# One kernel of two transformer layers: the first expert stage's down products in two halves, and the rotary passage ordered by halves with own queries

## The chip, the cores and the metric

The kernel runs as one program on the 8 NeuronCores of one Trainium2 chip. Nothing is exchanged between cores. The metric is the device time in microseconds of the slowest core. A batch of four sequences of 512 tokens (width 256) is shared by pairs of cores: both cores of a pair compute layer 0 for all 512 tokens, and in layer 1 each computes the keys and values of all tokens but the queries, and all that follows, for two of the four tiles of 128 tokens that are its own (`OWN`: tiles 0 and 3, or 1 and 2).

## What is computed

The reference, cut to what matters here:

```python
x = x + L0_attn(layernorm(x))            # chunked gated linear attention, 8 heads
x = x + L0_ffn(layernorm(x))             # 8 experts, F = 256, all computed, weighted per token
x = x + L1_attn(layernorm(x))            # this one:
    xn = rms_norm(x, rms_w)
    q, k, v = xn @ wq + bq, xn @ wk + bk, xn @ wv + bv     # 16 heads of 16
    q, k = apply_rope(q), apply_rope(k)
    probs = softmax(causal(q @ k.T / 4))
    return (probs @ v) @ wo + bo + residual
x = x + L1_ffn(layernorm(x))             # 16 routed experts (top 4) and a shared one, F = 176
```

Everything is float32. A large product is made as three f32r matmuls (`mm3`, L69 to L73): high by high, high by low, low by high, where the high part is the rounded value and the low part what is left.

## The kernel before

Five engines run hand-ordered programs that meet at semaphores. The stages are linear attention, experts 0 (`experts` with `tiles` = 4), rotary attention, experts 1 (`tiles` = 2).

**Expert stages.** The hidden width is cut in chunks of 128: 16 in experts 0 (`CH0`), 25 in experts 1. A chunk's weights (gate, up, down: 128 x 768) come through a ring of 8 slots (`WeightStream`, L124): SyncE loads `raw`, ScalarE rounds it to `hi` (L158), GpSimd makes `lo` (L164). For each chunk TensorE makes gate and up (`up`, 12 matmuls of 512 columns in experts 0, with xT moving), ScalarE the silu (L664), VectorE the gated product (L744), then the product with the routing weights (L778, into one PSUM bank in experts 0), ScalarE h_hi (L685), VectorE h_lo (L768), and TensorE the down product (`down`, L810: for each tile 3 matmuls of 256 columns, which gather in PSUM over all chunks). `ahead` = 4 chunks of up products run in front of h. h has `HB` = 3 buffers. In the loop of TensorE stand up(c+4) and down(c-1); the last up product is followed by six down products (chunks 10 to 15). In VectorE's round c stand h_lo of c-1, the scaled h of c, and the gated product of c+3; in ScalarE's h_hi of c, a rounding of the ring (`rounded`), the silu of c+4.

**From experts 0 to the rotary attention.** VectorE adds the experts' sum to x (`added`, L785 to L790) in two parts, both behind the semaphore `used` of the last chunk. Each half of the tokens then goes through statistics (L1203, L1207), variance (L1212, L1213), ScalarE's logarithm and exponential (L1115, L1117), three small steps (L1218 to L1220), the scaled x (L1222), transposes on TensorE (L1371), the high part on ScalarE (L1122) and the low part on VectorE (L1228). TensorE then projects keys (two banks, even and odd lanes), queries (all 512 tokens, two banks) and values (8 by 3 matmuls of 256 columns). VectorE turns them by the angles: products with cosine and sine (L1249), sum (L1255, L1261), the own queries picked by a table that is zero elsewhere and a sum over each slot's two tiles (L1263), low parts (L1258, L1265), with ScalarE's high parts (L1127, L1129) between. TensorE spreads keys and queries over lanes for four heads at a time (`stacked`, L1409, L1410), ScalarE and VectorE write them (L1133, L1140, L1272), VectorE adds the value bias (L1330), and the scores (L1433) with their maxima on VectorE (L1282) begin. `keep_clock` (L76 to L80) issues bf16 matmuls of 512 columns whose result nobody reads, where TensorE waits.

**GpSimd** splits the rotary weights (L115, L117, L1600) after low(7) and ahead of low(8), and makes the low parts of chunks 16 to 19 in six pieces at the end of experts 0, those of 20 to 23 within the rotary attention (`NEXT` = 4); there it also makes the residual and the low parts of the heads' outputs (L1097).

## Time and profile before

| | |
|---|---|
| median of 3 runs (lowest to highest) | 252.34 us (251.43 to 252.51) |
| the profiled execution | 252.16 us |
| its span, core 1, the slowest | 250.0 us (cores: 247.7 to 250.0) |
| busy: TensorE, VectorE, ScalarE, GpSimd | 230.7, 160.8, 126.5, 117.6 us |
| experts 0 until the last up product, in the timeline | up to 110.56 us |
| last down products and the rotary passage | 110.56 to 141.11 us |
| rotary attention's loops | to about 184 us |
| experts 1 | to 250 us |

Busy time of TensorE counts matmuls that overlap with their drain and the fillers of `keep_clock` too (80 matmuls on L80, 20.2 us), so its 92% is not a measure of useful work. The timeline's entries give the start, the length and, in brackets, how long the engine had been idle and what ended that.

### The profile page before, as it was taken

What the parts mean: (1) busy time and instruction counts of PE and PEld (TensorE: products, weight loads), DVE (VectorE), ACT (ScalarE), POOL (GpSimd) and SP (SyncE); (2) the same over time, 40 slices, a digit from 0 to 9 for tenths busy, and PEclk for the clock granted to TensorE, in tenths of its full rate; (3) what the DMA queues carried; (4) which work ended last, traced back from release to release, by engine and by line L of the source; (5) the groups of instructions that cost most, each with busy time, mean ns of one, the idle gap of its engine ahead of it and who ended that gap; (6) DMA issues with size and microseconds to landing.
All of it is one profiled execution on the core that took longest, in us unless ns stands there. A gap on an engine that the chain in (4) does not pass through costs nothing.

```text
span 250.0 us, 4614 instructions; the slowest of 8 cores (247.7 to 250.0 us)
## 1 busy us (share of the span) xinstructions
PE 230.7 (92%) x1650; PEld 185.0 (74%) x1650; DVE 160.8 (64%) x439; ACT 126.5 (51%) x251; POOL 117.6 (47%) x137
## 2 busy tenths in 40 slices
PE   7798998699999999999899999998978989999994
PEld 2587865487788888898579445564746989999983
DVE  2779777749673635356778778883385976555572
ACT  2579863243444444425351347757624547666341
POOL 7319860200997353549400358405331259998200
PEclk9799999799999999999999999999999999999998
DMA  5889000880023242427600000000029704660001
GB/s 144 265 275 305 30 3 0 272 243 3 0 63 126 67 126 66 127 63 185 195 0 0 0 3 1 0 4 1 3 67 260 242 1 125 185 191 9 3 0 42
DMA packets 10166, 23.07 MB, mean 92 GB/s; under 512 B 2080, under 2 KB 3616, under 8 KB 10016
## 3 DMA queue, kind: packets, MB, share of 16 engines
q1 hardware_dynamic: 10144, 22.79, 30.6%
q8 instruction: 13, 0.21, 0.3%
q14 instruction: 9, 0.07, 0.1%
HBM read 22.52 MB, written 0.26 MB: 91 GB/s over the span
## 4 chain that ended last, share of the span: by engine, by line
PE 71%; DVE 16%; ACT 5%; issue 3%; DMA 2%; POOL 1%; SPq 1%; DVEq 0%; ACTq 0%
PE psum L71 17%; PE psum L73 16%; PE psum L72 16%; PE psum L80 4%; PE psum L1433 3%; DMA con<-in_con 2%; PE psum L1471 2%; PE psum L1457 2%; DVE psum L1282 2%; PE psum L527 2%; DVE x_h_lo L768 1%; PE psum L1460 1%; DVE psum L778 1%; ACT a_q_stack L1140 1%; DVE x_xhat L715 1%
## 5 line engine op out<-in xcount | busy, mean ns | idle before, releaser
L164 POOL TENSOR_TENSOR ring_lo<-ring_raw,ring_hi 128x128 fp32r<-128x128 f32 (+2 forms) x96 | 83.1, 899 | 61.5 <-ACT ring_hi L158 27.8
L71 PE MATMUL psum<-x_xT_hi,ring_hi 128*128 128x256 f32 (+1 forms) x166 | 54.6, 329 | 0.8 <-POOL ring_lo L164 0.7
L72 PE MATMUL psum<-x_xT_lo,ring_hi 128*128 128x256 f32 (+1 forms) x166 | 53.8, 324 | 0.0
L73 PE MATMUL psum<-x_xT_hi,ring_lo 128*128 128x256 f32 (+1 forms) x166 | 53.8, 324 | 0.0
L744 DVE TENSOR_TENSOR x_gat<-psum,x_sil 128x256 f32<-128x256 f32 (+1 forms) x41 | 21.6, 528 | 36.2 <-PE psum L73 35.2
L664 ACT ACTIVATE x_sil<-psum 128x256 f32<-128x256 f32 (+1 forms) x41 | 19.0, 469 | 37.7 <-PE psum L73 37.7
L158 ACT ACTIVATE ring_hi<-ring_raw 128x768 fp32r<-128x768 f32 x41 | 33.9, 846 | 6.4 <-DMA ring_raw<-in_f 6.4
L71 PEld LDWEIGHTS psum<-x_xT_hi,ring_hi 128*128 128x128 f32 x166 | 31.5, 190 | 3.6 <-POOL ring_lo L164 0.9
L73 PEld LDWEIGHTS psum<-x_xT_hi,ring_lo 128*128 128x128 f32 x166 | 31.5, 190 | 2.8
L71 PE MATMUL psum<-ring_hi,x_h_hi 128*128 128x256 f32 x114 | 32.5, 285 | 0.8 <-DVE x_h_lo L768 0.7
L72 PEld LDWEIGHTS psum<-x_xT_lo,ring_hi 128*128 128x128 f32 x166 | 31.5, 190 | 2.2
L72 PE MATMUL psum<-ring_lo,x_h_hi 128*128 128x256 f32 x114 | 31.9, 280 | 0.0
L73 PE MATMUL psum<-ring_hi,x_h_lo 128*128 128x256 f32 x114 | 31.8, 279 | 0.0
L778 DVE TENSOR_TENSOR psum<-psum,x_gat 128x256 f32<-128x256 f32 (+1 forms) x38 | 20.5, 540 | 4.8 <-PE psum L871 2.9
L685 ACT ACTIVATE x_h_hi<-psum 128x256 fp32r<-128x256 f32 (+1 forms) x38 | 18.0, 474 | 10.2 <-DVE psum L778 10.2
L71 PEld LDWEIGHTS psum<-ring_hi,x_h_hi 128*128 128x128 f32 x114 | 21.4, 188 | 2.2 <-DVE x_h_lo L768 1.4
L72 PEld LDWEIGHTS psum<-ring_lo,x_h_hi 128*128 128x128 f32 x114 | 21.4, 188 | 0.5
L768 DVE TENSOR_TENSOR x_h_lo<-psum,x_h_hi 128x256 fp32r<-128x256 f32 (+1 forms) x38 | 20.1, 529 | 2.4 <-ACT x_h_hi L685 2.0
L73 PEld LDWEIGHTS psum<-ring_hi,x_h_lo 128*128 128x128 f32 x114 | 21.4, 188 | 0.0
L80 PE MATMUL psum<-conb 128*128 128x512 bf16 x80 | 20.2, 379 | 0.8 <-DVE x L790 0.8
L1282 DVE CUSTOM_DVE_ANT_0 psum<-psum,conb 128x512 f32<-128x512 f32 (+1 forms) x32 | 17.3, 579 | 2.3 <-PE psum L1433 2.3
L1152 ACT ACTIVATE a_prob<-psum 128x512 f32<-128x512 f32 x24 | 14.3, 599 | 8.0 <-PE psum L1460 7.8
(308 smaller groups left out, 404.9 us busy)
## 6 DMA issues: line engine op xcount, KB each, us to landing
ring_raw<-in_f SPq DMA_DIRECT2D x41, 384.0 KB, 4.0
l_rope<-in_rope SPq DMA_DIRECT2D x1, 1092.5 KB, 9.8
l_w_raw<-in_w SPq DMA_DIRECT2D x1, 768.0 KB, 4.3
con<-in_con SPq DMA_DIRECT2D x1, 528.5 KB, 8.1
x<-in_x SPq DMA_DIRECT2D x2, 256.0 KB, 3.4
a_w_raw<-in_w SPq DMA_DIRECT2D x1, 512.0 KB, 7.7
l_sel_raw<-in_stack SPq DMA_DIRECT2D x1, 512.0 KB, 5.9
l_wo_raw<-in_wo SPq DMA_DIRECT2D x1, 512.0 KB, 7.4
```

The lines of the kernel that those rows point to most:

```text
L71: pe.matmul(out, w_hi, x_hi, start=first, stop=False, skip_group_check=True)
L72: pe.matmul(out, w_hi, x_lo, start=False, stop=False, skip_group_check=True)
L73: return pe.matmul(out, w_lo, x_hi, start=False, stop=last, skip_group_check=True)
L80: pe.matmul(unread, left, right, start=True, stop=True, skip_group_check=True)
L158: act.activation(self.of(c).hi[:, :], self.of(c).raw[:, :], ACT.Copy).then_inc(self.s["high"], 1)
L164: last = pool.tensor_tensor(self.of(c).lo[:, part], self.of(c).raw[:, part], self.of(c).hi[:, part].bitcast(f32), ALU.subtract)
L664: act.activation(sil[c % DEEP][:, :], gate_at(c), ACT.Silu).then_inc(s["silu"], 1)
L685: act.activation(h_hi[c % HB][:, :], h_of(c), ACT.Copy).then_inc(s["h_hi"], 1)
L744: dve.tensor_tensor(gat[c % NG][:, :], up_at(c), sil[c % DEEP][:, :], ALU.mult).then_inc(s["gated"], 1)
L768: dve.tensor_tensor(h_lo[c % HB][:, :], h_of(c), h_hi[c % HB][:, :].bitcast(f32), ALU.subtract).then_inc(s["h_lo"], 1)
L778: dve.tensor_tensor(h_of(c), weights, gat[c % NG][:, :], ALU.mult).then_inc(s["scaled"], 1)
L1282: last = dve.tensor_tensor_reduce(score, score, later, 1.0, -BIG, ALU.add, ALU.max, mx[:, slot, h:h + 1])
```

## The change

- **Experts 0.** TensorE leaves out down products in its loop after chunk 9. At the end it runs the six last chunks for the tiles 0 and 1, signals `half`, and then the same chunks for the tiles 2 and 3, with `used` at each. The addition of part 0 waits on `half`. h gets 6 buffers, and `paired` sets silu and gated products of later chunks one, then two rounds of h later, so that h of a chunk is made sooner. The ring's roundings follow.
- **Norms of the expert stages.** Five groups of fillers stand ahead of the transposes of half 0 in both, where three did. In experts 1 the small root steps run once for both halves.
- **Rotary passage.** VectorE normalises half 0 before it adds part 1. Keys are projected, turned and split by halves. The queries are made for the own tiles alone: the weights carry two copies of the query columns, one of which is zero on a given core, and for each slot both candidate tiles are multiplied and summed, in matmuls of 128 columns (48 of them). The value bias comes in through two matmuls with one row of weights per tile, ScalarE copies the values, and the values' matmuls stand between the scores. The first group's queries are stacked twice, in two banks, for ScalarE and VectorE. VectorE spreads its heads in one instruction.
- **Ring.** `NEXT` is 2: high and low parts of chunks 18 and 19 are made in the rotary attention. GpSimd's split of the rotary weights handles 1024 instead of 768 columns, with the low part of chunk 8 between its two parts. The table of angles is shorter by 512 columns, the weights longer by 256 x 2.

The diff, cut to its core (the counts of semaphores, the host's tables and the allocation of buffers follow from it):

```diff
-NEXT = 4
+NEXT = 2
+LASTS = 6
+
+
+def paired(c):
+
+    return c + (0 if c < 4 else 1 if c < 7 else 2)
...
-    NG, HB = ahead, 3
+    NG, HB, lasts = (ahead, LASTS, LASTS) if tiles == NT else (ahead, 3, 1)
...
-            if c + ahead < chunks:
-                gate(c + ahead)
+            for at in range(ahead, chunks):
+                if beside_h(at - ahead) == c:
+                    gate(at)
...
         moments(0)
         if by_half:
-            roots(0)
+            roots(0, tiles_of(0))
             add_second(dve, 1)
             moments(1)
+            normalised(0)
+            roots(1, tiles_of(1))
         else:
             add_second(dve, 1)
-            roots(0)
-        normalised(0)
-        if not by_half:
             moments(1)
-        roots(1)
+            roots(1, slice(0, tiles))
+            normalised(0)
         normalised(1)
...
             if c >= 1 and HW > 1:
                 low(c - 1)
-            if c + ahead - 1 < chunks:
-                gated(c + ahead - 1)
+            if c == 0:
+                gated(ahead - 1)
+            for at in range(ahead, chunks):
+                if beside_h(at - ahead) + 1 == c:
+                    gated(at)
...
-        dve.wait_ge(stream.s["used"], first_chunk + chunks)
+        if part < parts - 1:
+            dve.wait_ge(s["half"], 1)
+        else:
+            dve.wait_ge(stream.s["used"], first_chunk + chunks)
         dve.tensor_tensor(xp, xp, psum[:, part * size:(part + 1) * size], ALU.add).then_inc(done, 1)
...
-        for f in range(2):
-            for step in ("stats", "var_eps", "rstd0"):
-                pe.wait_ge(s[step], f + 1)
-                if f == 0 or not by_half:
-                    keep_clock(pe, bank(5), *spare)
-            if f == 1 and by_half:
-                keep_clock(pe, bank(5), *spare, 1)
-            transposed(f)
+        steps = [(step, f, 2) for f in range(2) for step in ("stats", "var_eps", "rstd0")]
+        for step, f, times in steps[:5]:
+            pe.wait_ge(s[step], f + 1)
+            keep_clock(pe, bank(5), *spare, times)
+        transposed(0)
+        pe.wait_ge(s["rstd0"], 2)
+        keep_clock(pe, bank(5), *spare, 1)
+        transposed(1)
...
-            if c >= 1:
-                down(c - 1)
-        down(chunks - 1)
+            if 1 <= c <= chunks - lasts:
+                down(c - 1, range(tiles)).then_inc(stream.s["used"], 1)
+        for c in range(chunks - lasts, chunks):
+            last = down(c, range(HT))
+        last.then_inc(s["half"], 1)
+        for c in range(chunks - lasts, chunks):
+            down(c, range(HT, tiles)).then_inc(stream.s["used"], 1)
...
         pool.wait_ge(s["parts"], TOPS)
         residual()
-        pool.wait_ge(s["parts"], 2 * TOPS)
         stream.low(pool, CH0 + NEXT, 6)
         stream.low(pool, CH0 + NEXT + 1, 6)
+        pool.wait_ge(s["parts"], 2 * TOPS)
+        stream.low(pool, CH0 + NEXT + 2, 6)
+        stream.low(pool, CH0 + NEXT + 3, 6)
         low(0)
         pool.wait_ge(s["parts"], NST * TOPS)
-        stream.low(pool, CH0 + NEXT + 2, 6)
+        stream.low(pool, CH0 + NEXT + 4, 6)
         low(1)
         low(2)
-        stream.low(pool, CH0 + NEXT + 3, 6)
+        stream.low(pool, CH0 + NEXT + 5, 6)
...
-        for c in range(CH0 + NEXT, CH0 + RING - 2):
+
+        def keys_high(f):
+            act.wait_ge(s["k_rot"], f + 1)
+            act.activation(krot_hi[:, of(f)], krot[:, of(f)], ACT.Copy).then_inc(s["k_hi"], 1)
...
+        keys_high(0)
+        for c in range(CH0 + NEXT, CH0 + RING - 3):
             stream.high(act, c)
-        act.wait_ge(s["k_rot"], 1)
-        act.activation(krot_hi[:, :], krot[:, :], ACT.Copy).then_inc(s["rot_hi"], 1)
+        keys_high(1)
+        stream.high(act, CH0 + RING - 3)
...
         k_stacked(0)
         q_stacked(0)
+        values(0)
         k_stacked(1)
         q_stacked(1)
+        values(1)
...
         add_experts(dve, 0, 2, s["x_in"])
         moments(0)
+        normalised(0)
         add_experts(dve, 1, 2, s["x_in"])
-        normalised(0)
         moments(1)
...
         dve.wait_ge(ready["small"], 48)
         rest(0)
-
-        for i in range(HT):
-            dve.tensor_scalar(xhat[:, i, :], x[:, i, :], mv[:, i, 0:1], roots[:, 0, i:i + 1], ALU.subtract, ALU.mult)
+        normalised(1)
+        keys_turned(0)
         rest(1)
-        for i in range(HT, NT):
-            last = dve.tensor_scalar(xhat[:, i, :], x[:, i, :], mv[:, i, 0:1], roots[:, 0, i:i + 1], ALU.subtract, ALU.mult)
-        last.then_inc(s["xhat"], 1)
-
-        def angled(name, m, out, products, bias, table):
-            dve.wait_ge(s[f"{name}_psum"], m + 1)
-            dve.scalar_tensor_tensor(products[m][:, :], bank(out + m), cols[:, bias + m:bias + m + 1], rope[:, table + m * T:table + (m + 1) * T],
-                                     ALU.add, ALU.mult).then_inc(s[f"{name}_prod"], 1)
-
-        for m in range(2):
-            angled("k", m, 2, (ka, kb), 2, R_KC)
-        dve.wait_ge(s["k_prod"], 2)
-        dve.tensor_tensor(krot[:, :], ka[:, :], kb[:, :], ALU.add).then_inc(s["k_rot"], 1)
-        angled("q", 0, 4, (qa, qb), 0, R_QC)
-        dve.wait_ge(s["rot_hi"], 1)
-        dve.tensor_tensor(krot_lo[:, :], krot[:, :], krot_hi[:, :].bitcast(f32), ALU.subtract).then_inc(s["rot_lo"], 1)
-        angled("q", 1, 4, (qa, qb), 0, R_QC)
+        keys_low(0)
+        centred(0)
+        centred(1)
+        keys_turned(1)
+        query_product(0)
+        keys_low(1)
+        query_product(1)
         dve.wait_ge(s["q_prod"], 2)
-        step(dve.tensor_tensor(qa[:, :], qa[:, :], qb[:, :], ALU.add))
-        by_slot = qa[:, :].rearrange("p (s j t) -> p s j t", s=NS, j=per_slot)
-        dve.tensor_tensor(qrot[:, :].rearrange("p (s t) -> p s t", s=NS), by_slot[:, :, 0, :], by_slot[:, :, 1, :], ALU.add).then_inc(s["q_rot"], 1)
-        dve.wait_ge(s["rot_hi"], 2)
+        dve.tensor_tensor(qrot[:, :], qa[:, :], qb[:, :], ALU.add).then_inc(s["q_rot"], 1)
+        centred(2)
+        dve.wait_ge(s["q_hi"], 1)
         dve.tensor_tensor(qrot_lo[:, :], qrot[:, :], qrot_hi[:, :].bitcast(f32), ALU.subtract).then_inc(s["rot_lo"], 1)
+        centred(3).then_inc(s["xhat"], 1)
...
-            last.then_inc(s["qs_dve"], 1)
+            heads = HPT - on_act(t)
+            dve.tensor_tensor(q_stack[t % 3][:, on_act(t):, :], q_bank(t)[:, 0:TQ].unsqueeze(1).broadcast_to([P, heads, TQ]),
+                              rope[:, R_HEAD + on_act(t):R_HEAD + HPT].unsqueeze(2).broadcast_to([P, heads, TQ]), ALU.mult).then_inc(s["qs_dve"], 1)
...
+        def keys_of(f):
+            for m in range(2):
+                project(bank(2 + m), W1KA + m * P, of(f)).then_inc(s["k_psum"], 1)
+
+        def queries_of(slot, m):
+            for o, tiles in enumerate(OWN):
+                for k in range(KC):
+                    col = W1Q[o] + m * P
+                    last = mm3(pe, bank(4 + m)[:, slot * P:(slot + 1) * P], w.hi[:, k, col:col + P], w.lo[:, k, col:col + P],
+                               own_hi[k][:, tiles[slot], :], own_lo[k][:, tiles[slot], :], (o, k) == (0, 0), (o, k) == (len(OWN) - 1, KC - 1))
+            return last
...
+        transposed(0)
+        keep_clock(pe, misc, *spare, 2)
+        for step in ("stats", "var_eps"):
+            pe.wait_ge(s[step], 2)
             keep_clock(pe, misc, *spare, 2)
         pe.wait_ge(ready["w"], 1)
         pe.wait_ge(s["xT_lo"], 1)
-        project(bank(2), W1KA, of(0))
-        project(bank(3), W1KA + P, of(0))
-        project(bank(4), W1QA, of(0))
+        keys_of(0)
+        transposed(1)
+        queries_of(0, 0)
+        queries_of(0, 1)
         pe.wait_ge(s["xT_lo"], 2)
+        pe.wait_ge(s["k_prod"], 2)
+        keys_of(1)
         for m in range(2):
-            project(bank(2 + m), W1KA + m * P, of(1)).then_inc(s["k_psum"], 1)
-        project(bank(4), W1QA, of(1)).then_inc(s["q_psum"], 1)
-        project(bank(5), W1QA + P, slice(0, T)).then_inc(s["q_psum"], 1)
-        for i in range(NT):
-            for k in range(KC):
-                tt = slice(i * P, (i + 1) * P)
-                last = mm3(pe, v_bank(i // 2)[:, (i % 2) * D:(i % 2 + 1) * D], xT_hi[:, k, tt], xT_lo[:, k, tt],
-                           w.hi[:, k, W1V:W1V + D], w.lo[:, k, W1V:W1V + D], k == 0, k == KC - 1)
-            if i % 2:
+            queries_of(1, m).then_inc(s["q_psum"], 1)
+
+        def values(i, ks=range(KC)):
+            out, tt = v_bank(i // 2)[:, (i % 2) * D:(i % 2 + 1) * D], slice(i * P, (i + 1) * P)
+            if 0 in ks:
+                pe.matmul(out, ones[:, :], bv_hi[:, :], start=True, stop=False, skip_group_check=True)
...
+        pe.wait_ge(ready["bv"], 1)
+        values(0)
         pe.wait_ge(ready["sel"], 1)
-        pe.wait_ge(s["rot_lo"], 1)
-        keep_clock(pe, bank(3), *spare, 4)
         pe.wait_ge(s["rot_lo"], 2)
         keys_stacked(0)
+        pe.wait_ge(s["rot_lo"], 3)
         queries_stacked(0)
-        keep_clock(pe, bank(3), *spare, 3)
-        pe.wait_ge(s["ks"], 1)
-        keep_clock(pe, bank(3), *spare, 3)
-        pe.wait_ge(s["qs_dve"], 1)
-        keep_clock(pe, bank(3), *spare, 2)
+        values(1)
         for m in range(NU):
             scores(0, m)
-            if m >= 1:
-                keep_clock(pe, bank(4), *spare, 2)
             if m == 1:
+                values(2, (0,))
+            elif m == 2:
                 keys_stacked(1)
-            if m == 3:
+            elif m == 3:
+                values(2, (1,))
                 queries_stacked(1)
+            elif m == 4:
+                keep_clock(pe, bank(4), *spare, 1)
+        values(3)
...
-                                       {c - (5 if c < CH0 else 4): c for c in range(RING, CH0 + NEXT)}, 4)
...
-                split_rotary_weights(pool)
-                for c in range(RING, CH0):
+                split_rotary_weights[0](pool)
+                stream.low(pool, RING)
+                split_rotary_weights[1](pool)
+                for c in range(RING + 1, CH0):
...
+    w1 = [by_rows(np.concatenate([queries if own == tiles else np.zeros_like(queries) for own in OWN] + [even(k), odd(k), a["L1_attn_wv"]], 1))
+          for tiles in OWN]
```

## Rows read from the trace of the kernel before

**Rows 1.** Spans of the cores and their granted TensorE clock

```profile
core 1: 250.0 us, clock 0.983
...
core 6: 247.7 us, clock 1.000
```

**Rows 2.** Timeline of TensorE, 108 to 141 us: start, length, what, [idle before]

```profile
110.56 0.28 PE L71 MATMUL psum<-ring_hi,x_h_hi 128*128 128x256 f32 x1
...
111.96 0.28 PE L71 MATMUL psum<-ring_hi,x_h_hi 128*128 128x256 f32 x1
...
118.59 0.39 PE L71 MATMUL psum<-ring_hi,x_h_hi 128*128 128x256 f32 x1 [0.49 <-DVE x_h_lo L768]
...
121.11 3.55 PE L80 MATMUL psum<-conb 128*128 128x512 bf16 x15 [0.78 <-DVE x L790]
124.50 0.60 PE L1371 MATMUL psum<-con,a_xr 128*128 128x128 f32 x4
...
128.64 0.47 PE L71 MATMUL psum<-a_xT_hi,l_w_hi 128*128 128x256 f32 x1
```

**Rows 3.** Timeline of VectorE, 104 to 155 us

```profile
110.75 0.69 DVE L744 TENSOR_TENSOR x_gat<-psum,x_sil 128x512 f32<-128x512 f32 x1 [2.11 <-PE psum L73]
...
117.84 0.69 DVE L768 TENSOR_TENSOR x_h_lo<-psum,x_h_hi 128x512 fp32r<-128x512 f32 x1 [0.67 <-ACT x_h_hi L685]
120.36 0.69 DVE L790 TENSOR_TENSOR x<-x,psum 128x512 f32<-128x512 f32 x1 [1.83 <-PE psum L73]
...
122.24 0.16 DVE L1213 TENSOR_SCALAR a_ve<-a_mv 128x2 f32<-128x2 f32 x1
...
123.51 0.73 DVE L1222 TENSOR_SCALAR a_xr<-x,a_mv,a_roots 128x256 f32<-128x256 f32 x2
...
129.47 0.88 DVE L1228 SCALAR_TENSOR_TENSOR a_xT_lo<-psum,l_cols,a_xT_hi 128x256 fp32r<-128x256 f32 x2 [0.73 <-ACT a_xT_hi L1122]
...
137.76 0.43 DVE L1265 TENSOR_TENSOR a_qrot_lo<-a_qrot,a_qrot_hi 128x256 fp32r<-128x256 f32 x1 [0.48 <-ACT a_qrot_hi L1129]
```

**Rows 4.** Timeline of TensorE, 140 to 152 us

```profile
141.11 0.73 PE L1433 MATMUL psum<-a_k_stack,a_q_stack 128*128 128x512 f32 x2
```

**Rows 5.** Groups by line and form: operation, shapes, count, busy us, mean ns

```profile
L71 PEld LDWEIGHTS psum<-x_xT_hi,ring_hi 128*128 128x128 f32 x166 | 31.5, 190 | 3.6 <-POOL ring_lo L164 0.9 <-issue 0.2
...
L1471 PEld LDWEIGHTS psum<-a_prob,l_vs 128*32 128x32 f32 x144 | 3.7, 109 | 2.5 <-ACT a_prob L1152 0.9 <-issue 0.2
```

**Rows 6.** Timeline of TensorE, 178 to 207 us, the router's products

```profile
188.81 0.22 PE L831 MATMUL psum<-x_xT_hi,e_router 128*32 128x128 f32 x1
188.87 0.22 PE L831 MATMUL psum<-x_xT_lo,e_router 128*32 128x128 f32 x1
```

**Rows 7.** Busy engines, PEclk, DMA: cores 1 and 6; core 1's TensorE

```profile
48.00:50.00 2.00, 2.00 (x11) 1.73 (x10) 1.08 (x3) 0.60 (x1) 0.84 (x1) 0.50 1.01 316
...
48.00:50.00 2.00, 2.00 (x18) 1.75 (x16) 0.69 (x3) 0.59 (x1) 0.15 (x1) 1.00 1.03 317
...
50.01 0.41 PE L831 MATMUL psum<-x_xT_hi,e_router 128*16 128x256 f32 x1
50.23 0.41 PE L831 MATMUL psum<-x_xT_lo,e_router 128*16 128x256 f32 x1
```

**Rows 8.** Timelines of GpSimd (L117), ScalarE (L158), and GpSimd again

```profile
67.23 3.52 POOL L117 TENSOR_TENSOR l_w_lo<-l_w_raw,l_w_hi 128x1536 fp32r<-128x1536 f32 x1
...
77.19 0.85 ACT L158 ACTIVATE ring_hi<-ring_raw 128x768 fp32r<-128x768 f32 x1 [0.34 <-DMA ring_raw<-in_f]
...
170.70 0.73 POOL L1097 TENSOR_TENSOR a_o_lo<-a_o_t,a_o_hi 128x256 fp32r<-128x256 f32 x1 [11.73 <-ACT a_o_hi L1164]
```

**Rows 9.** Timeline of VectorE, 178 to 207 us

```profile
184.55 0.42 DVE L1364 TENSOR_TENSOR xo<-xo,psum 128x256 f32<-128x256 f32 x1
...
186.00 0.42 DVE L697 BATCH_NORM_STATS2 x_st<-xo 128x6 f32<-128x256 f32 x1
...
189.28 0.42 DVE L720 TENSOR_TENSOR x_xT_lo<-psum,x_xT_hi 128x256 fp32r<-128x256 f32 x1 [0.61 <-ACT x_xT_hi L656]
```

107 lines of the change are left out of this document (61 added, 46 removed).

## Prediction

> **What bounds the kernel now.** I read the spans of the cores first: core 1 is the slowest with 250.0 us, core 6 the fastest with 247.7 [rows 1]. The profiled execution took 252.16 us, so 2.16 us lie around the span; the median of the three runs shown is 252.34 us, and the sum below is made against 252.16 us and then raised by the 0.2 us between the two. The chain of work that ended last runs through TensorE for most of the span: its two dense stages of experts are TensorE throughput, one chunk of down products after the other without a gap (12 matmuls from 110.56 to 111.96, so 0.117 us each) [rows 2], and the change adds and removes little there. What can be won lies between them. So I read the stretch from the end of the first expert stage to the first score of the rotary attention in the timeline of each engine. The reader is to see four things in it. After the last up product TensorE starts the six last down products at 110.56; the last of them waits until 118.59 for h [rows 2, 3]. VectorE's first addition of the experts' sum starts only at 120.36, when all is done [rows 3]. From there to the first projection at 128.64 TensorE runs only fillers and eight transposes [rows 2]. The first score starts at 141.11 [rows 4]. From the addition to that score are 20.75 us in which the norm's and the rotation's small steps stand one after another.
>
> **h made sooner.** Before, VectorE makes gated product 15 at 110.75 and then still the low halves of chunks 12 to 15 and the scaled h of 13 to 15, a round of about 2.17 us each, so that the last low half starts at 117.84 [rows 3]. After, only low 14, scaled 15, ScalarE's h_hi and low 15 stand behind the same gated product: 110.75+0.61+0.79+0.73 (VectorE's steps of 0.69 with their issue)+0.67 (the wait for ScalarE, as in [rows 3]) brings the last low half to 113.5 and its end to 114.2. Three more buffers for h make it possible. Cost: two rounds of VectorE move ahead, each into the 2.1 us in which it waited for TensorE, so nothing.
>
> **Down products twice.** Six chunks x 2 tiles x 3 matmuls = 36 matmuls of 256 columns at a pitch of 0.117 us are 4.2 us for each half; no matmul is added, as each tile had its own already. The first halves run from 110.56, would end at 114.8, and with a wait of 0.2 us for h_lo of chunk 15 end at 115.25. VectorE adds half 0 at 115.35, 5.0 us sooner than 120.36 [rows 3]. The second halves end at 119.4 and cover the first norm: from 120.36 to the start of the scaled x of L1222 at 123.51 plus its 0.73 were 3.88 us [rows 3], so 119.2 now. The half 1 addition is at 119.55; nothing is queued behind its wait that could have run, since half 0's x is finished by then.
>
> **The passage, step by step** (a step of VectorE on 512 columns takes 0.69, on 256 columns 0.43 [rows 3]; ScalarE's on 256 columns are taken as equal). Transposes of half 0 start at 119.4, ScalarE's high part ends at 120.9, VectorE has addition and moments of half 1 until 121.6 (2.04 us as between 120.36 and the end of L1213, 122.24+0.16 [rows 3]) and the low part until 122.5. Keys of half 0: 12 matmuls, 122.55 to 124.05. Normalised half 1 ends at 123.8, its transposes at 124.5, its low part at 126.4 (before 129.47+0.88 = 130.35 [rows 3]). TensorE makes the queries of the first slot meanwhile, then keys of half 1, then the queries of the second slot.
>
> **Own queries.** Before, 12 matmuls of 256 and 6 of 512 columns, 2.8 us. After, 48 of 128 columns, each with a load of 128 weight columns; no row has that form. Floor: the router's products in f32r, 128 columns with 32 weight columns, start 0.06 apart [rows 6]. Other bound: a plain load of 128 columns lasts 190 ns, of 32 columns 109 ns [rows 5], so 96 columns cost 81 ns, and 128 would occupy the load path for 108 ns of the 190; the f32 transposes with such loads, four in 0.60 us with the last one's drain, start 0.11 apart [rows 2]. I take 0.108, by the transposes, which have the full loads: 2.6 us per slot. The first slot then ends at 127.1, 0.7 later than its cover (the low part at 126.4); the keys of half 1 end at 128.5, the second slot at 131.1. At 0.06 both would be 0.7 and 1.15 us shorter on the path.
> The TensorE page of the Trainium skill ("TensorE: Matmul & The Clock Gate", section "LDWEIGHTS") states columns / 1.2 ns, 107 ns here, and the section "Back-to-back issue gap" gives 81 ns for load and matmul pairs at 128 columns; by 81 ns the second slot would be 1.9 us and the sum 1.3 us lower, a rival below. The two lengths of load in rows 5 agree with the first of them.
>
> **To the first score.** Second query product 131.4 to 131.9, their sum to 132.3, ScalarE's high part to 132.8, low part to 133.2 (before it started at 137.76 [rows 3]), stacking 133.3 to 134.1, heads spread by both engines at once (before one after the other) to 135.0. ScalarE's two more roundings of ring chunks, 0.85 us each, stand where it waited for the keys' sum; their loads are issued from 115.8 on. GpSimd's two more low parts (5 us) fall behind the residual, where it sat idle for 11.7 us [rows 8]. So the first score is at 135.0 instead of 141.11 [rows 4]: **6.1 us won**. The values, 8 matmuls more with one row of weights (0.9 us), are taken out of fillers' places, but the last eight stand ahead of two scores and the turning of the maxima: **0.4 us lost** there. VectorE loses the four additions of the values (1.4 us), which its wait for the scores covered.
>
> **Ahead of it.** GpSimd splits 1024 instead of 768 columns: the 3.52 us of L117 [rows 8] and its copy grow by a third, 1.7 us; chunk 8 is put in front of wo, and chunk 9's rounding moves behind h_hi of chunk 5, from 77.19 [rows 8] to 79.8. Its low part would end at 82.5; the products want it at 82.56. **0.1 us lost.** The queries' additional bytes (256 KB) are what the shorter table of angles saves.
> In the first norm TensorE gets four more fillers. Core 1's clock was at 0.50 from 48 to 50 us, core 6's at 1.00 [rows 7]; core 1 had reached the second half's router products only at 50.01, and they then ran at 0.21 apart [rows 7] instead of 0.117. If the clock stays, the routing comes **0.7 us sooner** on the slow cores, those that are measured.
>
> **Second expert stage's norm.** Roots for both halves at once: the statistics of half 1 follow the addition of 184.55 at 185.0 instead of 186.00; three chained steps of 0.2 us go, one scaling comes behind. The second low part starts at 188.8 instead of 189.28 [rows 9]: **0.45 us won**.
>
> **Sum.** 6.1-0.4-0.1+0.7+0.45 = 6.75 us; 252.16-6.75+0.2 = 245.6, rounded to 245.5 us.
>
> **Rivals.** (a) Loads of full weights overlap fully, pitch 0.06 to 0.08: the slots are 1.15 to 1.9 us shorter together, 244.0 us. For it: the router's pitch; against: its loads have 32 columns. 0.23. (b) TensorE's clock falls once in the passage, between 119.4 and 122.5, where 1.4 us of fillers stand (six of the kind whose 15 take 3.55 us [rows 2]), against 15 of them for half 0 alone before; it fell near 47 us, where they were thin as well; 3 us of products at half speed cost 1.5 us, and the 0.7 of the first norm may be missing as well: 247.4 us. 0.17. (c) The change doesn't do what it says: h is no sooner, since ScalarE or VectorE is held in its order; the first half then ends near 119.7, and 4.3 us of the gain are gone: 249.8 us. 0.06. (d) Slower: the weights of the small matmuls aren't loaded ahead. Then each costs its load of 0.19 [rows 5] and, by the drain that follows a lone matmul of 128 columns, up to 0.22 - 0.06 = 0.16 of its own [rows 6]: 0.35 instead of 0.108; 48 of them add 11.6 us on the path: 257 us. The point from which it decides is a pitch of 0.25. Against it: in all dense stretches the next load runs beside the matmul. 0.03.
>
> **How the numbers follow.** Forecast 0.51, (a) 0.23, (b) 0.17, (c) 0.06, (d) 0.03. The range reaches from (a), with some of the clock's effect on top, to (b): 243.5 to 248.2 us; it leaves out (c), (d) and the edges. A difference under 0.5% (1.3 us) can't be told from none here. Faster by more: all but (d) and a rest, 0.95; within: 0.02, for a pitch near 0.25; slower: 0.03.
>
> **What would show it.** The first half's addition on VectorE about 5 us sooner than before, with TensorE in down products until 4 us later; the own queries' pitch in TensorE's timeline (0.06, 0.108 or over 0.2); the first score 20 us after the addition of half 0 (19.7 by the sum); the granted clock at 48 to 50 us on cores 0, 1 and 5, and again in the passage; no wait of the products for the low part of chunk 9. The forecast is wrong if the maxima of the first four heads don't come 5.5 to 6 us sooner, or if GpSimd's additional low parts push o_lo late, which scaled steps of VectorE wait for.

## The result and the profile after

| | before | after |
|---|---|---|
| median (lowest to highest), us | 251.88 (251.26 to 252.51) | 248.48 (248.26 to 249.13) |
| ratio of the times | 1 | 0.9868, 95% interval 0.9838 to 0.9899 |
| profiled execution, its span | 252.16, 250.0 | 248.68, 246.5 |
| forecast | | 245.5, range 243.5 to 248.2 |

The change makes the kernel 3.4 us faster, half of the 6.75 us that the sum said, and 0.3 us outside the range. (A fourth execution of the kernel before, of 251.26 us, takes its median from 252.34 to 251.88.) Some executions, whatever the kernel, show a lower granted clock on the cores of one or both dies and take 6 to 9% longer; the numbers here leave them out. To find the missing 3 us I compared the two traces milestone by milestone. Spans of the cores after:

```profile
core 3: 246.5 us, clock 0.986
...
core 5: 244.5 us, clock 0.992
```

The milestones on each kernel's slowest core (core 1 before, core 3 after), in us; "won" is how much shorter the stretch that ends there became:

| milestone on VectorE | before | after | won | forecast |
|---|---|---|---|---|
| gated product 0, behind the first norm | 56.94 | 55.74 | 1.20 | 0.7 |
| gated product 8 | 81.36 | 80.19 | -0.03 | 0 |
| gated product 9 | 85.56 | 85.31 | -0.92 | -0.1 |
| gated product 15 | 110.75 | 110.65 | -0.15 | 0 |
| first maxima of the scores | 141.65 | 135.46 | 6.09 | 6.1 |
| split of the second maxima | 153.43 | 147.74 | -0.50 | -0.4 |
| split of the third maxima | 161.25 | 155.69 | -0.13 | 0 |
| split of the fourth maxima | 169.57 | 166.96 | **-2.95** | 0 |
| experts 1: first step behind the router | 191.85 | 188.68 | 0.56 | 0.45 |

The rows sum to 3.17 us; the last addition is 3.23 us sooner and the span 3.5. A "split" is the pair of small VectorE steps that divides the maxima of eight heads into a high and a low part.

**The passage came as forecast.** Timeline of VectorE after, which answers to [rows 3]:

```profile
110.65 0.69 DVE L751 TENSOR_TENSOR x_gat<-psum,x_sil 128x512 f32<-128x512 f32 x1 [2.11 <-PE psum L79]
...
113.41 0.69 DVE L775 TENSOR_TENSOR x_h_lo<-psum,x_h_hi 128x512 fp32r<-128x512 f32 x1 [0.66 <-ACT x_h_hi L692]
115.23 0.69 DVE L803 TENSOR_TENSOR x<-x,psum 128x512 f32<-128x512 f32 x1 [1.13 <-PE psum L79]
...
119.36 0.69 DVE L803 TENSOR_TENSOR x<-x,psum 128x512 f32<-128x512 f32 x1 [0.20 <-PE psum L79]
...
125.33 0.88 DVE L1255 SCALAR_TENSOR_TENSOR a_xT_lo<-psum,l_cols,a_xT_hi 128x256 fp32r<-128x256 f32 x2 [0.37 <-ACT a_xT_hi L1138]
...
132.62 0.43 DVE L1301 TENSOR_TENSOR a_qrot_lo<-a_qrot,a_qrot_hi 128x256 fp32r<-128x256 f32 x1 [0.16 <-ACT a_qrot_hi L1151]
...
135.46 0.70 DVE L1319 CUSTOM_DVE_ANT_0 psum<-psum,conb 128x512 f32<-128x512 f32 x1 [0.89 <-PE psum L1480]
```

Half 0 is added at 115.23 (forecast 115.35, before 120.36), half 1 at 119.36 (119.55), the last low part of h starts at 113.41 (113.5). The own queries on TensorE, as against [rows 2] and [rows 6]:

```profile
124.32 0.27 PE L78 MATMUL psum<-a_xT_lo,l_w_hi 128*128 128x128 f32 x1
...
126.77 0.27 PE L79 MATMUL psum<-a_xT_hi,l_w_lo 128*128 128x128 f32 x1
126.88 0.34 PE L77 MATMUL psum<-a_xT_hi,l_w_hi 128*128 128x256 f32 x1
...
130.88 0.27 PE L79 MATMUL psum<-a_xT_hi,l_w_lo 128*128 128x128 f32 x1
```

22 steps in 2.45 us are a pitch of 0.111 us, where 0.108 was taken. The Trainium skill's "TensorE: Matmul & The Clock Gate", section "LDWEIGHTS (loading the stationary operand)", gives columns / 1.2 ns for a load, an estimate of 107 ns here. The pitch lies within 4% of that, though each load's record lasts 0.19 us. The 81 ns that its section "Back-to-back issue gap" gives for 128 columns does not hold for these f32r matmuls.

**Then 2.95 us go between two splits of the maxima.** Timeline of VectorE on core 3 (L1330 and L1332 write minus the maxima of eight heads as high and low part, 128x8):

```profile
147.74 0.18 DVE L1330 TENSOR_SCALAR l_mparts<-a_mx 128x8 fp32r<-128x8 f32 x1
147.95 0.30 DVE L1332 SCALAR_TENSOR_TENSOR l_mparts<-a_mx,l_mparts 128x8 f32<-128x8 f32 x1
...
155.69 1.71 DVE L1330 TENSOR_SCALAR l_mparts<-a_mx 128x8 fp32r<-128x8 f32 x1
157.43 0.17 DVE L1332 SCALAR_TENSOR_TENSOR l_mparts<-a_mx,l_mparts 128x8 f32<-128x8 f32 x1
```

and the timeline of GpSimd beside it, which answers to the idle time in [rows 8]:

```profile
146.10 1.27 POOL L1108 TENSOR_TENSOR xo<-a_pa,l_rows 128x512 f32<-128x512 f32 x1
147.34 10.03 POOL L170 TENSOR_TENSOR ring_lo<-ring_raw,ring_hi 128x128 fp32r<-128x128 f32 x24
168.07 0.73 POOL L1112 TENSOR_TENSOR a_o_lo<-a_o_t,a_o_hi 128x256 fp32r<-128x256 f32 x1 [10.70 <-ACT a_o_hi L1184]
```

A step of 0.17 us lasts 1.71 us and ends at 157.40, when the run of 24 low parts ends (147.34 + 10.03 = 157.37). All eight cores show it, with 1.70 to 1.73 us. At the second split, 0.6 us into the run, L1332 took 0.30 instead of 0.17; that is the 0.13 us lost ahead of the third split. In the kernel before, the run was half as long and began behind a split:

```profile
153.90 5.07 POOL L164 TENSOR_TENSOR ring_lo<-ring_raw,ring_hi 128x128 fp32r<-128x128 f32 x12 [0.77 <-DVE l_mparts L1295]
```

It was over at 158.97, ahead of the next split at 161.25. Splits are 7.8 us apart: a run of 5 us fits between two, one of 10 us cannot.

**TensorE's clock** is the other half of the loss. The stretches list us, then the busy us of TensorE, its weight loads, VectorE, ScalarE and GpSimd with their instructions, then the granted clock (1.00 is 2.4 GHz, 0.50 is 1.2 GHz), the DMA share and GB/s. Core 3 after:

```profile
156.00:158.00 2.00, 0.13 (x1) 0.16 (x2) 1.97 (x4) 0.87 (x3) 1.36 (x4) 1.00 0.00 0
158.00:160.00 2.00, 2.00 (x24) 1.03 (x26) 1.13 (x3) 1.34 (x3) 0.00 (x0) 0.78 0.02 4
160.00:162.00 2.00, 2.00 (x15) 1.01 (x7) 0.60 (x1) 0.00 (x0) 0.00 (x0) 0.50 0.03 8
```

```profile
157.87 0.41 PE L1491 MATMUL psum<-con,l_mparts 128*128 128x128 f32 x2 [1.90 <-DVE a_row_inv L1341]
```

TensorE stands still for 1.90 us until the split is done, and then its clock is at 0.50. So it is on cores 3, 4 and 6, where the third and the fourth split are 11.3 to 11.4 us apart. On the other five it stays at 1.00 and they are 9.8 to 9.9 apart, against 8.32 before: 1.5 us by the held step on every core, 1.4 to 1.5 more by the clock on three.

**In the first expert stage** the low part of chunk 9 comes late. GpSimd and then TensorE's weight loads:

```profile
73.67 1.85 POOL L170 TENSOR_TENSOR ring_lo<-ring_raw,ring_hi 128x768 fp32r<-128x768 f32 x1 [0.71 <-ACT ring_hi L164]
75.46 1.04 POOL L121 CAST l_wo_hi<-l_wo_raw 128x1024 fp32r<-128x1024 f32 x1
76.58 2.41 POOL L123 TENSOR_TENSOR l_wo_lo<-l_wo_raw,l_wo_hi 128x1024 fp32r<-128x1024 f32 x1
78.93 0.28 POOL L1655 CAST l_ones<-con 1x128 fp32r<-1x128 f32 x1
79.16 0.39 POOL L1656 CAST l_bv_hi<-l_rows 1x256 fp32r<-1x256 f32 x1
79.63 0.73 POOL L1658 TENSOR_TENSOR l_bv_lo<-l_rows,l_bv_hi 1x256 fp32r<-1x256 f32 x1
80.33 3.62 POOL L170 TENSOR_TENSOR ring_lo<-ring_raw,ring_hi 128x768 fp32r<-128x768 f32 x2
```

```profile
82.21 0.19 PEld L77 LDWEIGHTS psum<-x_xT_hi,ring_hi 128*128 128x128 f32 x1 [0.86 <-POOL ring_lo L170]
```

### The profile page after: what moved, and what is told of

Same layout as the page of the kernel before. It is cut to its first block, busy times and chain, and to the rows that moved or that the text cites. A ratio compares the mean times of both kernels' runs of the same rounds, so it can differ in the third digit from the quotient of the medians.

```text
span 246.5 us, 4603 instructions; the slowest of 8 cores (244.5 to 246.5 us)
## 1 busy us (share of the span) xinstructions
PE 225.9 (92%) x1647; PEld 184.7 (75%) x1647; DVE 160.2 (65%) x432; ACT 127.1 (52%) x254; POOL 120.3 (49%) x140
## 4 chain that ended last, share of the span: by engine, by line
PE 68%; DVE 17%; POOL 4%; ACT 4%; issue 3%; DMA 3%; DVEq 0%; ACTq 0%
PE psum L77 17%; PE psum L79 16%; PE psum L78 16%; PE psum L1518 3%; PE psum L1480 3%; POOL ring_lo L170 2%; PE psum L1504 2%; DVE psum L1319 2%; PE psum L533 2%; DMA ring_raw<-in_f 2%; DMA x<-in_x 1%; PE psum L86 1%; PE psum L1507 1%; POOL l_wo_lo L123 1%; DVE x_st L705 1%
## 5 line engine op out<-in xcount | busy, mean ns | idle before, releaser
L1319 DVE CUSTOM_DVE_ANT_0 psum<-psum,conb 128x512 f32<-128x512 f32 (+1 forms) x32 | 17.3, 580 | 5.8 <-PE psum L1480 5.7
L86 PE MATMUL psum<-conb 128*128 128x512 bf16 (+1 forms) x37 | 9.9, 377 | 1.3 <-DVE x_st L705 0.7
```

The lines of the kernel that those rows point to most:

```text
L1319: last = dve.tensor_tensor_reduce(score, score, later, 1.0, -BIG, ALU.add, ALU.max, mx[:, slot, h:h + 1])
```

## The experiments

Theory P: GpSimd's long run holds VectorE's step, and TensorE's standstill behind it costs the clock as well. Rivals: the clock falls there anyway (C), the long step is a record without effect (K), the loss lies in the first expert stage (S). Each kernel is the changed one but for its diff; where "both repairs" is said, it is the fifth. Ratios are to the kernel before, run beside it. Its medians beside the experiments were 252.1 to 253.3 us, beside the changed kernel 251.88, so between the changed kernel and an experiment the ratio tells more than the us.

| kernel | us | ratio (95%) | third to fourth split |
|---|---|---|---|
| changed kernel | 248.48 | 0.9868 (0.9838 to 0.9899) | 9.8; 11.3 on 3 cores |
| 1 low parts apart | 246.18 | 0.9749 (0.9724 to 0.9774) | 8.3 |
| 2 other form of the step | 248.21 | 0.9843 (0.9821 to 0.9864) | 9.8; 11.3 on 5 cores |
| 3 chunk 9 first | 248.78 | 0.9853 (0.9821 to 0.9885) | 9.8; 11.4 on 3 cores |
| 4 fillers in the standstill | 247.45 | 0.9806 (0.9789 to 0.9823) | 9.8 |
| 5 both repairs | 245.42 | 0.9722 (0.9699 to 0.9745) | 8.3 |
| 6 longer run | 251.16 | 0.9936 (0.9908 to 0.9964) | 12.8 to 13.7 |
| 7 pieces with gaps | 246.33 | 0.9745 (0.9714 to 0.9777) | 8.5 |
| 8 late run | 246.24 | 0.9736 (0.9663 to 0.9809) | 8.5 |
| 9 late run, 2 us ahead | 245.99 (one execution) | | 8.6 |

### 1. Low parts between the splits

```diff
         residual()
+        pool.wait_ge(s["parts"], 2 * TOPS)
         stream.low(pool, CH0 + NEXT, 6)
         stream.low(pool, CH0 + NEXT + 1, 6)
-        pool.wait_ge(s["parts"], 2 * TOPS)
+        pool.wait_ge(s["parts"], 3 * TOPS)
         stream.low(pool, CH0 + NEXT + 2, 6)
```

> The changed kernel with GpSimd's four low parts of chunks 18 to 21 set between VectorE's splits of the maxima: two behind the second split, two behind the third, instead of all four in one run from the residual on. Theory P (VectorE's small step L1330 on the third maxima, 1.71 us instead of 0.17, is held by GpSimd's run of low parts, on all eight cores): the four copies of L1330 take 0.17 to 0.18 each and L1332 at the second 0.17 instead of 0.30; the first maxima of the last four heads come 1.6 us sooner against the third's; if TensorE's clock falls at 156 to 162 us only because TensorE then stands still, it stays at 1.00 there on all cores. Time 248.5 - 1.6 - 0.9 (half of the 1.45 us that cores with the fallen clock lose, and the slowest core is not always one of them) = 246.0, between 245.2 and 246.9. Theory C (the clock falls there anyway, on some three of eight cores, and sets the slowest): 247.0 to 247.6, clock 0.50 in two windows of the cores concerned. Theory K (VectorE's long step is a record without effect, another wait stands behind it): 248.2 to 248.8.

246.18 us, where P said 246.0 and C 247.0 or more. Timelines of GpSimd and of VectorE on its slowest core:

```profile
149.24 5.04 POOL L170 TENSOR_TENSOR ring_lo<-ring_raw,ring_hi 128x128 fp32r<-128x128 f32 x12 [0.81 <-DVE l_mparts L1333]
157.07 5.02 POOL L170 TENSOR_TENSOR ring_lo<-ring_raw,ring_hi 128x128 fp32r<-128x128 f32 x12 [2.79 <-DVE l_mparts L1333]
```

```profile
156.61 0.18 DVE L1331 TENSOR_SCALAR l_mparts<-a_mx 128x8 fp32r<-128x8 f32 x1
156.82 0.17 DVE L1333 SCALAR_TENSOR_TENSOR l_mparts<-a_mx,l_mparts 128x8 f32<-128x8 f32 x1
```

The same 24 pieces, begun right behind a split, cost nothing. The clock stays at 1.00 there on all eight cores. C and K fall.

### 2. The step in another form

```diff
-dve.tensor_scalar(parts[0].bitcast(f32r), mx[:, :, :], -1.0, None, ALU.mult)
+dve.scalar_tensor_tensor(parts[0].bitcast(f32r), mx[:, :, :], -2.0, mx[:, :, :], ALU.mult, ALU.add)
```

> The changed kernel with L1330 in another form, GpSimd's run as it is: -2 times the maxima plus the maxima in place of -1 times the maxima, the same numbers, by the instruction kind of L1332 beside it, with two inputs. L1332 took 0.30 us inside the same run. Theory P1 (a one-input step of VectorE from SBUF to SBUF waits until GpSimd's run ends, a two-input step at most for one piece of it, 0.45 us): the step takes 0.2 to 0.6 at the third maxima, and the time is 246.0 to 246.8. Theory P2 (any step of VectorE from SBUF to SBUF waits for the end of the run): 1.7 us stay and the time is 248.2 to 248.8.

```profile
155.01 1.71 DVE L1330 SCALAR_TENSOR_TENSOR l_mparts<-a_mx 128x8 fp32r<-128x8 f32 x1
```

The step takes 1.70 to 1.74 us on all cores, and the time is unchanged: P2. For this step the kind of instruction, with one input or two, makes no difference.

### 3. Chunk 9's low part first

The three copies become a function of their own, `split_rotary_weights[2]`:

```diff
                 split_rotary_weights[1](pool)
-                for c in range(RING + 1, CH0):
+                stream.low(pool, RING + 1)
+                split_rotary_weights[2](pool)
+                for c in range(RING + 2, CH0):
```

> The changed kernel with GpSimd's low part of chunk 9 ahead of the three small copies for the values' bias (1.4 us), not behind them. Theory S (the first expert stage loses 0.92 us between gated products 8 and 9, where TensorE waits for that low part until 82.2 us, and 0.9 of the 1.2 us that the clock gave back in the first norm go there): the wait is gone or under 0.1 us, all that follows is 0.8 to 0.9 us sooner, 247.6 us, between 247.2 and 248.0. Rival (chunk 9's rounding at 78.6 to 79.5, or the pace of VectorE, is next by 0.1 us, or chunk 10 then waits): 248.2 to 248.7.

Gated products 8 and 9 are now 4.34 to 4.36 us apart on all cores, where they were 4.41 to 5.12. The total doesn't show it: 248.78 against 248.48 us, intervals overlapping. The 0.9 us was core 3's own; the median core lost 0.3 there, and of that 0.15 stay. S is no more than a small part.

### 4. Fillers in the standstill

```diff
+            if t == 1:
+                pe.wait_ge(s["prob"], 9)
+                keep_clock(pe, bank(6), *spare, 7)
             if more:
                 maxima_turned(t + 1)
```

> The changed kernel with seven fillers of TensorE (512 columns, 0.23 us each) in the pause of 1.9 us in which it waits for the third maxima; the pause stays. Theory C (the standstill of TensorE makes its clock fall at 156 to 162 us on some cores, three of eight in the profile, worth 1.45 us on each): clock 1.00 there on all cores, L1330 still 1.7 us, the slowest core 0.7 to 1.4 us sooner: 247.0 to 247.8. Rival (the clock falls for another cause, or a slower core takes the place): clock 0.50 as before on some cores, 248.2 to 248.8.

The step is still held for 1.70 to 1.73 us, the clock is 1.00 there on all cores, and the time 247.45 us. Core 0 there, the stretches that answer to those of core 3 above:

```profile
156.00:158.00 2.00, 1.57 (x8) 0.57 (x7) 1.97 (x4) 1.00 (x3) 1.49 (x4) 1.00 0.00 0
158.00:160.00 2.00, 2.00 (x28) 1.09 (x28) 1.25 (x3) 1.34 (x3) 0.00 (x0) 1.00 0.06 12
```

So of the 2.3 us between the changed kernel and the first experiment 1.0 is the clock and 1.3 the held step (by the ratios 1.6 and 1.4).

### 5. Both repairs

Edits 1 and 3 in one kernel.

> Both repairs in one kernel: GpSimd's low parts set between the splits of the maxima, and chunk 9's low part ahead of the three small copies. The first alone gave 246.2 us. The second alone shortened the stretch from gated product 8 to 9 to 4.35 us on all cores, from 4.41 to 5.12 in the changed kernel (median 4.50), so 0.15 us on most cores and 0.8 on the slowest. Theory: the two do not touch each other, 245.9 us, between 245.4 and 246.3. Rival (the second is worth nothing since other cores set the end): 246.2 to 246.6.

245.42 us, faster than the kernel before and the changed one. It is also what the forecast (245.5) had said for the changed one, in part by luck: the first norm's clock gave 0.5 us more than its term. Against the first experiment alone the intervals overlap, so what the second repair adds to the total isn't shown.

### 6. A longer run

```diff
         stream.low(pool, CH0 + NEXT + 2, 6)
+        for i in range(4):
+            pool.tensor_tensor(pb[:, i // 2, i % 2 * P:i % 2 * P + P], pa[:, 0, 0:P], pa[:, 0, P:2 * P], ALU.subtract)
         stream.low(pool, CH0 + NEXT + 3, 6)
```

> The changed kernel with four more pieces of the same shape (128x128, subtraction of two SBUF inputs, results that nobody reads) inside GpSimd's run of low parts: it lasts 4 x 0.42 = 1.7 us longer. Theory R (VectorE's step is held until the run has ended, however many pieces still follow): L1330 at the third maxima takes 1.71 + 1.7 = 3.4 us, its end follows the run's end, all that follows is 1.7 us later: 250.1 us. Theory W (it is held for a bounded time, or by something that ends with the chunk): 1.7 to 2.2 us for L1330, 248.2 to 248.8.

GpSimd and VectorE on its slowest core:

```profile
155.03 1.69 POOL L1121 TENSOR_TENSOR a_pb<-a_pa 128x128 f32<-128x128 f32 x4
156.69 2.50 POOL L170 TENSOR_TENSOR ring_lo<-ring_raw,ring_hi 128x128 fp32r<-128x128 f32 x6
```

```profile
155.87 3.35 DVE L1332 TENSOR_SCALAR l_mparts<-a_mx 128x8 fp32r<-128x8 f32 x1
```

156.69 + 2.50 = 159.19, and the step ends at 159.22: the end follows the run's end, past eight pieces of 0.42 us. The four pieces add 1.64 us to the step. TensorE now stands still for 3.54 us, and its clock falls on all eight cores:

```profile
159.69 0.60 PE L1493 MATMUL psum<-con,l_mparts 128*128 128x128 f32 x2 [3.54 <-DVE a_row_inv L1343]
```

The kernel is 2.7 us longer by the us, 1.7 by the ratios. R holds: by the ratios its 1.7 us is what came, by the us 1.1 more. The slowest cores of the changed kernel had the fallen clock already.

### 7. Gaps between the pieces

```diff
         for i in range(pieces):
...
+            if drained and i < pieces - 1:
+                last.then_inc(sem, 1)
+                pool.wait_ge(sem, n * (pieces - 1) + i + 1)
```

> The changed kernel with a wait of GpSimd for its own last piece between all the pieces of that run (by a semaphore), the place and the order as they are. Theory G (what holds VectorE is that GpSimd starts the next piece without a gap): with a gap after each piece VectorE's step comes in at the next one, L1330 takes 0.2 to 0.6 us, the time is that of the kernel with the low parts set apart, 246.2 us, between 245.6 and 247.0. Theory E (GpSimd keeps what it holds across the gap, or takes it again first): 1.7 us or more, since the run itself gets longer by the gaps: 248.3 to 249.5.

```profile
147.47 12.82 POOL L170 TENSOR_TENSOR ring_lo<-ring_raw,ring_hi 128x128 fp32r<-128x128 f32 x24
```

```profile
155.94 0.17 DVE L1336 TENSOR_SCALAR l_mparts<-a_mx 128x8 fp32r<-128x8 f32 x1
156.15 0.41 DVE L1338 SCALAR_TENSOR_TENSOR l_mparts<-a_mx,l_mparts 128x8 f32<-128x8 f32 x1
```

The run is longer by 2.8 us and still covers the split, but VectorE waits for 0.24 us instead of 1.54. 246.33 us: G.

### 8 and 9. How long a run has to be

Chunks 20 and 21 begin shortly ahead of the third split, so that a run of 12 pieces (5.0 us) covers it: `pool.wait_ge(s["parts"], 2 * TOPS)` becomes `pool.wait_ge(s["max"], 3 * NU - 1)`, in the ninth `3 * NU - 2`.

> The changed kernel with the run of low parts cut in two: chunks 18 and 19 as they are, chunks 20 and 21 only from the last but one group of the third maxima on, some 2 us ahead of VectorE's step L1330. That step was let in after 0.13 us when it came 0.4 us after the start of a run (the second maxima), and held to the end of the run when it came 8.3 us after its start (the third). Theory B (only the first piece or two of a run let VectorE in; behind them it is held to the run's end): the run of 5.0 us ends 3.0 us after L1330's start, which takes 2.8 to 3.2 us, and the time is 249.5 to 251.5 us. Theory L (a long run is what holds it, a short one lets it in at the next piece): L1330 takes 0.2 to 0.6 us and the time is 246.0 to 247.0 us.

> As the kernel before, with the run of chunks 20 and 21 one group of maxima earlier: there it began 0.72 us ahead of L1330 (not 2 us, as its text had it), and VectorE was let in (0.19, and 0.38 for L1332). Now it begins about 1.95 us ahead, with 7 of its 12 pieces still to come. Theory B (only the first pieces of a run let VectorE in; behind them it is held to the run's end): L1330 takes about 5.0 - 1.95 = 3.1 us, 249.5 to 251.0 us. Theory L (a run of 5 us lets VectorE in wherever it comes, only one of 10 us holds it): L1330 and L1332 together 0.4 to 0.9 us, 246.0 to 247.0 us.

In the eighth the run began only 0.72 us ahead of the step, not 2; the step took 0.19 and L1332 0.38, 246.24 us. The ninth, GpSimd and VectorE:

```profile
153.79 5.03 POOL L170 TENSOR_TENSOR ring_lo<-ring_raw,ring_hi 128x128 fp32r<-128x128 f32 x12 [1.40 <-DVE a_mx L1319]
```

```profile
155.69 0.26 DVE L1330 TENSOR_SCALAR l_mparts<-a_mx 128x8 fp32r<-128x8 f32 x1
155.99 0.38 DVE L1332 SCALAR_TENSOR_TENSOR l_mparts<-a_mx,l_mparts 128x8 f32<-128x8 f32 x1
```

1.90 us behind the run's start and 3.1 ahead of its end VectorE is let in, and loses 0.3 us for both steps; the time was 245.99 us, from one execution. B falls. What decides between 1.9 us behind the start of a run (let in) and 8.3 us (held to the end), length or place, stays open.

### 10. Without the halves

```diff
-    NG, HB, lasts = (ahead, LASTS, LASTS) if tiles == NT else (ahead, 3, 1)
+    NG, HB, lasts = (ahead, LASTS, 1) if tiles == NT else (ahead, 3, 1)
```

> The kernel with both repairs, with the down products of the last six chunks not split by token halves except for the last one; h is made as soon as in the changed kernel. It prices the halves alone. Theory H: half 0 of the sum is complete after 66 instead of 36 matmuls of 256 columns from 110.6 us on, so VectorE's first addition is 30 x 0.117 - 0.4 (the wait for the last h at the end of the first halves, which then is covered) = 3.1 us later, and the norm of half 0 loses its cover: 3.1 us more than with both repairs, 249.0 us, between 248.4 and 249.6. Theory N (h made sooner was what counted; the halves only spread the same products): under 1 us more, 246.0 to 246.9.

249.93 us (ratio 0.9893, 0.9871 to 0.9915), 4.5 us more than with both repairs. VectorE on core 7:

```profile
113.43 0.69 DVE L775 TENSOR_TENSOR x_h_lo<-psum,x_h_hi 128x512 fp32r<-128x512 f32 x1 [0.66 <-ACT x_h_hi L692]
118.45 0.69 DVE L803 TENSOR_TENSOR x<-x,psum 128x512 f32<-128x512 f32 x1 [4.32 <-PE psum L79]
```

h is as early as it was, but the sum waits 4.32 us for TensorE: it starts 7.78 us behind gated product 15, against 4.58 with both repairs, 3.2 later, where H said 3.1. From gated product 15 to the first split it is 33.1 us here against 29.9 with both repairs, on the other cores 33.4 to 34.5. TensorE stands still in the norm, and the clock then falls to 0.50 on all eight cores, from about 120 to 123 us on, which H had not counted; its range ended at 249.6 us. Stretches of core 2:

```profile
118.00:120.00 2.00, 0.00 (x0) 0.00 (x0) 1.33 (x8) 0.41 (x2) 0.00 (x0) 0.93 0.99 292
120.00:122.00 2.00, 0.95 (x4) 0.89 (x6) 1.90 (x7) 0.00 (x0) 0.00 (x0) 0.50 0.66 229
```

This is rival (b) of the prediction: it comes when the second halves don't cover the norm. The halves are worth 4.5 us, the clock included, and 3.2 of it is the later addition; what the sooner h is worth by itself was not run.

### 11. Half of the own queries' products

```diff
-            for o, tiles in enumerate(OWN):
+            for o, tiles in enumerate(OWN[:1]):
```

> The kernel with both repairs, with only the first owner's half of the own queries' products: 24 of 48 matmuls of 128 columns, so the second owner's columns of the weights (zero on half of the cores, the real ones on the others) are left out. It prices them on the path. They follow each other at 0.111 us in the changed kernel's trace, so TensorE loses 24 x 0.111 = 2.7 us of work. Theory Q (as in the prediction: the first slot outlasts its cover by 0.7 us and the second slot lies on the path whole): 0.7 + 1.3 = 2.0 us less, 243.9 us, between 243.4 and 244.4. Rival (VectorE's keys and normalised halves set the passage, the products are hidden): 0 to 0.7 us less, 245.2 to 245.9; the clock can fall in the pause instead.

Half of the cores lack the products of their own queries here, so the kernel only prices them. 244.28 us, 1.1 less than with both repairs (ratio 0.9666, 0.9641 to 0.9690; 1.4 by the ratios). From the addition of half 1 to the first maxima: 14.6 against 16.1 us on core 1, so 24 matmuls are worth 1.5 us of the 2.0 said. TensorE, and then VectorE:

```profile
125.53 0.39 PE L77 MATMUL psum<-a_xT_hi,l_w_hi 128*128 128x256 f32 x1 [0.55 <-DVE a_xT_lo L1256]
```

```profile
128.69 0.43 DVE L1273 TENSOR_TENSOR a_krot_lo<-a_krot,a_krot_hi 128x256 fp32r<-128x256 f32 x1
129.03 0.48 DVE L1278 SCALAR_TENSOR_TENSOR a_qb<-psum,l_cols,l_rope 128x256 f32<-128x256 f32 x1
```

The first slot's 0.7 us on the path is right: from the addition of half 1 to the keys of half 1 it was 7.52 us after the change and is 6.87 here, and they now wait for their low part. Behind the second slot VectorE is next by 0.5 us: its second query product follows the step ahead of it without a wait, where in the changed kernel it waited 0.52 for TensorE.

### 12 and 13. The clock elsewhere

The twelfth has both repairs and the expert stages' fillers as they were before the change.

> The kernel with both repairs, with the first expert stage's fillers of the norm as before the change. It prices the clock in that norm. Theory F (the fillers in the second half's norm are what keeps the clock there; on three of eight cores of the kernel before it stood at 0.50 at 48 to 50 us, and gated product 0 came at 56.9 instead of 55.95 on a core that shared only the dip at 8 to 14 us): the clock falls at 46 to 51 us again on some cores, and the time is 0.9 to 1.0 us more than with both repairs, 246.8, between 246.3 and 247.3. Rival (it doesn't fall, or it strikes cores that are not the slowest): 245.7 to 246.2.

247.00 us (0.9793, 0.9745 to 0.9841), 1.6 more, though the two intervals touch. The clock falls in the first norm on cores 2 and 5. But the edit also put the transposes of half 0 in experts 1 back ahead of the waits for half 1, and from the fourth split to the last addition it is 77.3 us on every core against 76.3: 1.0 us of the 1.6 lies there, which the expectation had not foreseen. The first norm's clock is thus not priced by this run alone. By two cores of the kernel before it is an estimated 1.0 us: gated product 0 stands at 56.94 on core 1, at 55.95 on core 4, whose clock fell at 8 to 14 us only.

The thirteenth has both repairs and one filler more in TensorE's first pause.

> The kernel with both repairs and one filler of TensorE of 256 columns more (0.9 us at the low clock) in its first pause of 1.2 to 2.2 us, before the constants' transposes at 8.2 to 9.2 us. In nearly all executions seen the clock falls at 8 to 14 us on five to six of the eight cores (0.72 on the mean), and such cores make gated product 0 at 56.0 instead of 55.1. Theory (the pause is what lets it fall): it stays at 1.00 on more cores and the time is up to 0.9 us less than with both repairs alone: 245.0. Rival (it falls on as many cores): same time. Second rival (the filler delays the transposes of the cores whose constants come early, or the clock falls later instead, on the cores that were spared): 0 to 0.6 us more.

```diff
+        keep_clock(pe, bank(7)[:, 0:2 * P], at[0][:, 0, :], at[0][:, 0:2, :], 1)
```

245.23 us (0.9715, 0.9692 to 0.9739) against 245.42: no difference that can be told. Only cores 3 and 6 had the fallen clock at 8 to 14 us, where six had it with both repairs; in the profiled execution seven cores have spans of 241.4 to 243.3 us, and core 6 with 244.5, whose constants came last (9.73 us), sets the time:

```profile
10.00:12.00 2.00, 2.00 (x11) 2.00 (x11) 0.49 (x1) 0.87 (x2) 1.41 (x2) 0.50 0.76 247
12.00:14.00 2.00, 2.00 (x11) 1.94 (x11) 1.45 (x4) 0.85 (x2) 1.53 (x2) 0.50 1.03 329
```

## Why the prediction missed, step by step

- **h sooner and the halves: right** (115.23 against 115.35), so rival (c) falls.
- **Own queries: right in pitch** (0.111 against 0.108), so rivals (a) and (d) fall. By the prediction's sum leaving out half of them would give back 2.0 us; experiment 11 gives 1.5 us of the passage.
- **First score: right**, 6.09 us won against 6.1; values 0.5 lost against 0.4.
- **The step that failed** is "GpSimd's two more low parts (5 us) fall behind the residual, where it sat idle", costed at nothing. The idle time was there. But I looked only at what is queued on GpSimd itself, not at who shares something with it. In their new place the low parts form one run of 10 us across a split, which holds VectorE for 1.5 us and through the standstill takes TensorE's clock on three cores. Experiment 1 gives 2.3 us back (3.0 by the ratios) by moving two waits, and with chunk 9 3.1 us: 245.42.
- The Trainium skill has the rule that I should have weighed here. "SBUF — State Buffer", section "Who interferes with whom", says that VectorE and GpSimd share a pair of ports. By it a step of VectorE in a 2-port mode, or with two SBUF inputs against a GpSimd instruction that reads SBUF, is blocked by one that was issued first for the whole of that instruction. The traces agree that the step is blocked (experiments 1 and 7), in either form (2); that the ports are the reason, no run here shows. They differ in how long: 1.54 us over four ends of pieces, 3.18 us over eight (6); only with a gap, or early in a run, was it one piece or less.
- My own list of what would show the forecast wrong named these low parts, but for o_lo, their next reader on GpSimd, and not for VectorE.
- **Chunk 9: a term mis-sized**, -0.92 on core 3 (0.3 on the median core) against -0.1. Its low part was ready at 82.15, close to the forecast 82.5, but the products want it at 81.35, not at 82.56. With the clock's 1.2 us all of that stage moved ahead, GpSimd's chain too (its copy L121 starts at 64.49, where the one of before started at 65.68), so the low part should have come near 81.3. On core 3 it didn't: GpSimd stood still 0.71 us ahead of chunk 8's low part (73.67), for a rounding that ScalarE could begin only when the weights had landed, at 72.74. On the five cores without such a wait 0.2 to 0.3 us are lost.
- **The clock in the first norm: right in kind**, 1.2 instead of 0.7, of which some 1.0 is the clock by experiment 12's estimate. Rival (b) had the right mechanism in the wrong place: with the halves the clock stays up in the passage, and falls between 156 and 162 us.
- **Second expert stage's norm**: 0.56 against 0.45.

The order of the misses by size, on core 3: 1.5 us held step, 1.4 clock, 0.8 chunk 9; the first norm gave 0.5 more than forecast.

## What to carry to other kernels

Idle time of an engine is no free place by itself: before work is moved into it, list what the other engines do there and what they share with it. GpSimd's long elementwise runs on SBUF belonged behind VectorE's small steps on the critical path here, not across them; where a run must cross one, a wait between the pieces lets VectorE in for 0.24 us instead of 1.54. And where a stall like the 1.9 us here stops TensorE, price the clock with it, or put fillers there (1.0 to 1.6 us here).
